# Graph messages made per source tile, summed over types in one bank per 512 target nodes

## The edit

For each source tile, one product of 512 columns now makes the messages of all four types at once (`term`: the state of 128 nodes is stationary, the four weight matrices move). VectorE adds the bias out of the bank, ScalarE makes the high half in fp16 and VectorE the low half; the weights are scaled beforehand by a power of two for each output feature, which is taken back when the sums are read. The adjacency products then have one message tile of one type as stationary operand and up to 512 targets moving, and the four types are summed in the same bank. The targets of a step are taken in seven chunks of three or four tiles; in the last one, two column ranges are separate products. For the last source tile, with 53 nodes, two types share the 128 rows. The count matrix is loaded in pieces (one chunk of targets, five source tiles) into a ring of four buffers. The gates work on a whole chunk. The terms of the next step, and in the last step the outputs, are issued between the products of the following chunk. The first step's terms are made beside the second SAGE pass. Type counts, type biases, the transposes of the state and the loops over tiles in the steps (now written out) are gone. A copy of the features goes to DRAM and back for the outputs.

```diff
+CHUNKS = [(0, 4), (4, 8), (8, 12), (12, 15), (15, 18), (18, 21), (21, Q)]
+NC7 = len(CHUNKS)
...
+GQ = 5
+NQG = Q // GQ
+SLOT_N = 4 * 2 * GQ * P
+RING = 4
...
+        def spans(c):
+
+            a, b = CHUNKS[c]
+            if b < Q:
+                return [(a, b, slice(0, P), slice(0, (b - a) * P))]
+            few = (b - a) * FEW
+            return [(a, b, slice(0, FEW), slice(0, few)), (a, b - 1, slice(FEW, P), slice(few, few + (b - a - 1) * REST))]
...
+            def load(g, u):
+
+                a, b = CHUNKS[g % NC7]
+                slot, done = ring[(g * NQG + u) % RING], s["a_loaded%d" % ((g * NQG + u) % RING)]
+                into = slot.rearrange("p (t d n) -> p t d n", t=4, d=2)
+                of = adj[a:b].rearrange("t p (d n) -> p t d n", d=2)
+                n = min(GQ, Q - 1 - u * GQ) * P
+                for d in range(2):
+                    sp.dma_start(into[:, 0:b - a, d, 0:n], of[:, :, d, u * GQ * P:u * GQ * P + n]).then_inc(done, 16)
+                if u == NQG - 1:
+                    for d in range(2):
+                        sp.dma_start(into[64 * d:64 * d + 64, 0:b - a, 0, n:n + P], of[0:64, :, d, (Q - 1) * P:Q * P])\
+                          .then_inc(done, 16)
...
+            for n in range(RING, PIECES):
+                sp.wait_ge(s["used"], n - RING + 1)
+                if n == ((STEPS - 1) * NC7 + 1) * NQG:
+                    sp.dma_start(featT, feat_dram).then_inc(s["feat_in"], 16)
+                load(*divmod(n, NQG))
...
+            def term(k, q):
+
+                if k < Q:
+                    pe.wait_ge(s["tln_copied"], q // 4 + 1)
+                else:
+                    pe.wait_ge(s["h_updated"], next(c for c, (a, b) in enumerate(CHUNKS) if q < b) + 1 + (k // Q - 1) * NC7)
+                if k >= 2:
+                    pe.wait_ge(s["t_tmp"], k - 1)
+                pe.matmul(B[:, 5 + 2 * (k % 2), 0:K * P], hT[:, q * P:(q + 1) * P], w[:, WET:WET + K, :]
+                          .rearrange("p k o -> p (k o)"), start=True, stop=True).then_inc(s["t_psum"], 1)
...
+                if g >= NS + 3:
+                    for i, q in enumerate((9, 11, 16, 18)):
+                        steps.setdefault(q, []).append((first_term, 4 * (g - NS - 3) + i))
...
+            LATE = Q - 4
+
+            def products(g, q):
+
+                t, c = divmod(g, NC7)
+                n = g * NQG + q // GQ
+                i, u = n % RING, q // GQ
+                if q % GQ == 0:
+                    pe.wait_ge(s["a_loaded%d" % i], 16 * sum(2 if m % NQG < NQG - 1 else 4 for m in range(i, n + 1, RING)))
+                edges = ring[i].bitcast(F8).rearrange("p (t d q r e) -> p t d q r e", t=4, d=2, q=GQ, e=2)
+                a0 = CHUNKS[c][0]
+                for part in range(2):
+                    for k in range(K if q < Q - 1 else 2):
+                        for a, b, r, at in spans(c):
+                            ins = pe.matmul(B[:, g % 2, at], terms(t, q)[part][:, k * P:(k + 1) * P],
+                                            edges[:, 0:b - a, k // 2 if q < Q - 1 else 0, q % GQ, r, k % 2],
+                                            start=q == 0 and part == 0 and k == 0 and r.start == 0,
+                                            stop=q == Q - 1 and part == 1 and k == 1 and r.stop == P)
+                if q % GQ == GQ - 1:
+                    ins.then_inc(s["used"], 1)
...
+            def gates(g):
+                c = g % NC7
...
+                if g:
+                    pe.wait_ge(s["h_updated"], g)
+                if g > (STEPS - 1) * NC7:
+                    pe.wait_ge(s["out_ready"], c)
+                z = width(c)
+                for bank, wi, wh in ((2, WIH, WHH), (3, WIH + 1, WHH + 1)):
+                    pe.matmul(B[:, bank, 0:z], w[:, wi, :], aT[:, 0:z], start=True, stop=False)
+                    for a, b, r, at in spans(c):
+                        ins = pe.matmul(B[:, bank, at], w[:, wh, :], h_tiles[:, a:b, r], start=False, stop=r.stop == P)
+                    ins.then_inc(s["gates_psum"], 1)
+                for a, b, r, at in spans(c):
+                    pe.matmul(B[:, 6, at], w[:, WHH + 2, :], h_tiles[:, a:b, r], start=True, stop=True)
+                pe.matmul(B[:, 4, 0:z], w[:, WIH + 2, :], aT[:, 0:z], start=True, stop=True).then_inc(s["gates_psum"], 1)
...
+            def beside(g):
+
+                t, c = divmod(g, NC7)
+                if g == 0:
+                    return {**{2 * i + 2: [(first_term, 20 + i)] for i in range(4)},
+                            12: [(turn_norm, NS - 1)], 17: [(first_term, Q - 1)]}
+                before = g - 1
+                steps = {3: [(gates, before)]}
+                if before < (STEPS - 1) * NC7:
+                    for i, q in enumerate(range(*CHUNKS[before % NC7])):
+                        steps[10 + 2 * i] = [(next_term, (before // NC7 + 1) * Q + q)]
+                else:
+                    steps[11] = [(output, before % NC7)]
+                    steps[16] = [(turn_output, before % NC7)]
+                return steps
+
+            for g in range(STEPS * NC7):
+                t, c = divmod(g, NC7)
+                if g >= 2:
+                    pe.wait_ge(s["a_copied"], g - 1)
+                steps = beside(g)
+                pe.wait_ge(s["t_ready"], (t + 1) * Q if c else t * Q + (LATE if t else 20))
+                if g == 1:
+                    pe.wait_ge(s["tout_done"], 2 * NS)
+                for q in range(Q):
+                    if c == 0 and q == (LATE if t else 20):
+                        pe.wait_ge(s["t_ready"], (t + 1) * Q)
+                    for step, of in steps.get(q, ()):
+                        step(of)
+                    products(g, q)
+            gates(STEPS * NC7 - 1)
+            output(NC7 - 1)
+            turn_output(NC7 - 1)
...
+            def summed(k):
+
+                dve.wait_ge(s["t_psum"], k + 1)
+                if k >= 2:
+                    dve.wait_ge(s["t_hi"], k - 1)
+                    dve.wait_ge(s["t_ready"], k - 1)
+                dve.tensor_tensor(ttmp[k % 2], B[:, 5 + 2 * (k % 2), 0:K * P], bet, ALU.add).then_inc(s["t_tmp"], 1)
+
+            def low(k):
+
+                dve.wait_ge(s["t_tmp"], k + 1)
+                dve.wait_ge(s["t_hi"], k + 1)
+                to, tmp = terms(k // Q, k % Q), ttmp[k % 2]
+                if k % Q < Q - 1:
+                    ins = dve.tensor_tensor(to[1], tmp, to[0], ALU.subtract)
...
+            for g in range(STEPS * NC7):
+                t, c = divmod(g, NC7)
+                update(g)
+                if t < STEPS - 1:
+                    make((t + 1) * Q + CHUNKS[c][0], (t + 1) * Q + CHUNKS[c][1])
+                else:
+                    output(c)
```

More of the change, by code:

```diff
@@ L90 @@
 F8 = mybir.dt.float8e4
+H_BOUND = 11.5
+EXPONENT = 0x7F800000
+CHUNKS = [(0, 4), (4, 8), (8, 12), (12, 15), (15, 18), (18, 21), (21, Q)]
+NC7 = len(CHUNKS)
+REST = P - FEW
+GQ = 5
+NQG = Q // GQ
+SLOT_N = 4 * 2 * GQ * P
+RING = 4
+PIECES = STEPS * NC7 * NQG
 U8 = mybir.dt.uint8
@@ L175, in dense_kernel, with terms @@
             .rearrange("p (b i c e) -> p b i c e", b=2, c=2 * QH, e=2)
[L177 to L181, removed]
+        featT = flat_rows
+        flat_blk = blk[:, :, :, :].rearrange("p a b n -> p (a b n)")
+        ring = [flat_blk[:, 2 * NP + i * SLOT_N:2 * NP + (i + 1) * SLOT_N] for i in range(RING - 1)] + [slots[:, 0:SLOT_N]]
+        slotf = slots[:, :].bitcast(F32)
+        ttmp = [slotf[:, SLOT_N // 2 + i * SC:SLOT_N // 2 + (i + 1) * SC] for i in range(2)]
+        bet = slotf[:, SLOT_N // 2 + 2 * SC:SLOT_N // 2 + 3 * SC]
+        TN = K * P
+        at_blk = 2 * NP + (RING - 1) * SLOT_N
+        half_at = lambda of, i: of[:, i * TN // 2:(i + 1) * TN // 2].bitcast(F16)
+        low_odd = [half_at(flat_rows, i) for i in range(12)]
+        low_odd += [flat_blk[:, at_blk + i * TN:at_blk + (i + 1) * TN].bitcast(F16) for i in range(7)]
+        low_odd += [half_at(work, i) for i in (0, 1, 2, 3, 14, 15)]
+        def terms(t, q):
+            at = [wide[:, q * UW + i * TN:q * UW + (i + 1) * TN].bitcast(F16) for i in range(3)]
+            return (at[2], low_odd[q]) if t % 2 else (at[0], at[1])
         meanT = [work[:, i * SC:(i + 1) * SC] for i in range(2)]
@@ L290, in _ @@
-            sp.wait_ge(s["stored"], 16 * NS)
+            sp.wait_ge(s["mean_ready"], 2 * NS)
+            for u in range(RING):
+                load(0, u)
+            sp.wait_ge(s["tln_copied"], NS)
+            sp.dma_start(feat_dram, hT).then_inc(s["feat_out"], 16)
+            for n in range(RING, PIECES):
[3 more added lines that the diff above has]
+                load(*divmod(n, NQG))
@@ L293, in _ @@
+            for c in range(NC7):
+                a, b = CHUNKS[c]
+                sp.wait_ge(s["out_ready"], c + 1)
+                full = min(b, Q - 1)
+                sp.dma_start(out[a * P:full * P, :].rearrange("(q p) f -> p q f", p=P), xr[:, a:full, :])\
+                  .then_inc(s["stored"], 16)
```

(157 more changed lines are left out.)

323 lines of the change are left out of this document (76 added, 247 removed).

## The program it belongs to

```python
h = features
for _ in range(3):
    t = jnp.einsum('nd,kod->kno', h, W_et) + b_et[:, None, :]
    msg = t[etypes, src]
    a = jax.ops.segment_sum(msg, dst, num_segments=n_nodes)
    h = _gru_cell(a, h, W_ih, b_ih, W_hh, b_hh)
gate = jax.nn.sigmoid(jnp.concatenate([h, features], axis=1) @ i_w.T + i_b)
return gate * (h @ j_w.T + j_b)
```

## The kernel as it stood

| What | Value |
|---|---|
| Median of 3 runs | 1553.9 us (1550.27 to 1554.53) |
| Profiled execution, its own time | 1554.28 us |
| Span of the profiled execution | 1552.5 us |
| TensorE (PE) busy | 1329.5 us, 86% of the span |
| VectorE busy | 602.5 us, 39% |
| ScalarE busy | 423.4 us, 27% |
| VectorE busy from 430 to 490 us (second SAGE pass) | 40.06 us of 60 |
| Mean granted TensorE clock | 0.978 of full speed |
| Adjacency products of the steps (L531) | 3750, 819.7 us busy |
| Loads of adjacency planes | 73 of 1600 KB, 6.9 us from issue to landing |
| DMA over the span | 173.32 MB, 112 GB/s |
| Largest share of the chain that ended last | PE 81%, of it L531 51% |

### One profiled run, no edit

The page is one execution under the profiler, slowest core; times in us unless marked ns, Lnnn a source line. Parts: engine busy times, 40 slices in busy tenths (PEclk is TensorE's granted clock), DMA queues, the critical chain, the costliest instruction groups (busy, mean ns, idle before and its releaser), DMA issues.

```text
span 1552.5 us, 25531 instructions
## 1 busy us (share of the span) xinstructions
PE 1329.5 (86%) x9675; PEld 771.7 (50%) x9675; DVE 602.5 (39%) x1506; ACT 423.4 (27%) x938; POOL 45.4 (3%) x32
## 2 busy tenths in 40 slices
PE   4243444599888899999999999999998999999996
PEld 3233433344444455555555655555555555555553
DVE  6799999758676211111111111111112111111113
ACT  0767999612123311111111111111112111111111
POOL 2800000000000000000000000000000000000000
PEclk9999999999999699999999999999999999999997
DMA  4223444420100333333331233333333333333301
GB/s 134 100 87 128 199 181 169 198 98 1 42 1 30 140 127 127 127 127 126 124 119 35 107 126 122 127 127 127 127 127 127 127 127 127 127 123 121 120 16 44
DMA packets 21162, 173.32 MB, mean 112 GB/s; under 512 B 2208, under 2 KB 5625, under 8 KB 8201
## 3 DMA queue, kind: packets, MB, share of 16 engines
q1 hardware_dynamic: 20329, 172.08, 29.1%
q0 software_dynamic: 800, 0.82, 0.2%
HBM read 129.89 MB, written 43.00 MB: 111 GB/s over the span
## 4 chain that ended last, share of the span: by engine, by line
PE 81%; DVE 10%; issue 3%; POOL 3%; ACT 1%; DVEq 1%; DMA 0%; SPq 0%; ACTq 0%
PE banks L531 51%; PE banks L366 5%; PE banks L491 4%; PE banks L492 4%; PE banks L546 4%; DVE d_work L985 3%; POOL d_wide L303 3%; PE banks L554 2%; PE banks L555 2%; DVE d_work L886 2%; DVE d_work L988 2%; PE banks L557 1%; PE banks L556 1%; PE banks L424 1%; PE banks L431 1%
## 5 line engine op out<-in xcount | busy, mean ns | idle before, releaser
L531 PE MATMUL banks<-d_wide,d_rows 128*128 128x512 fp8e4 (+1 forms) x3750 | 819.7, 376 | 1.0 <-ACT d_wide L758 1.0
L531 PEld LDWEIGHTS banks<-d_wide,d_rows 128*128 128x128 f16 x3750 | 369.8, 99 | 395.4 <-issue 1.3
L366 PE MATMUL banks<-d_work 64*128 64x63 f16 x3136 | 108.7, 237 | 138.0 <-DVE d_work L988 138.0
L1160 DVE SCALAR_TENSOR_TENSOR d_work<-banks,d_bias,d_work 128x128 f32<-128x128 f32 (+1 forms) x75 | 26.1, 347 | 498.6 <-ACT d_work L815 498.6
L662 ACT ACTIVATE d_blk<-banks 128x800 uint16<-128x800 f32 (+1 forms) x200 | 165.4, 827 | 39.5 <-PE banks L366 39.5
L814 ACT ACTIVATE d_work<-banks,d_brz 128x128 f32<-128x128 f32 (+1 forms) x75 | 27.4, 365 | 535.9 <-PE banks L557 535.9
L366 PEld LDWEIGHTS banks<-d_work 64*128 64x128 f16 x3136 | 90.3, 123 | 157.3 <-ACT d_wide L663 120.8
L886 DVE TENSOR_TENSOR d_work<-d_lanes,d_lane 128x2048 f16<-128x2048 int16 x100 | 121.0, 1210 | 0.0
L1152 DVE SCALAR_TENSOR_TENSOR d_blk<-banks,d_blk 128x128 f32 x72 | 21.0, 292 | 234.0 <-ACT d_blk L803 234.0
L803 ACT ACTIVATE d_blk<-banks 128x128 f32 x72 | 20.0, 278 | 247.6 <-PE banks L539 247.6
L546 PE MATMUL banks<-d_wide,d_w 128*128 128x128 f32 (+1 forms) x600 | 80.3, 277 | 0.0
(11 more groups left out here) (189 smaller groups left out, 1039.5 us busy)
## 6 DMA issues: line engine op xcount, KB each, us to landing
d_wide<-adj SPq DMA_DIRECT2D x73, 1600.0 KB, 6.9
adj<-d_blk SPq DMA_DIRECT2D x12, 3200.0 KB, 9.6
d_blk<-d_inv_dram SPq DMA_DIRECT2D x2, 1600.0 KB, 8.8
adj<-d_blk SPq DMA_DIRECT2D x1, 1600.0 KB, 14.4
out<-d_xr SPq DMA_DIRECT2D x6, 256.0 KB
d_w<-weights SPq DMA_DIRECT2D x1, 1088.0 KB
d_wide<-dst_r SPq DMA_DIRECT2D x2, 408.0 KB, 4.7
d_wide<-src_r SPq DMA_DIRECT2D x1, 408.0 KB, 4.8
```

The lines of the kernel that those rows point to most:

```text
L366: ins = pe.matmul(B[:, 2 * j + h, i * HQ:(i + 1) * HQ], oh_low[64 * h:64 * h + 64, buf, r // 2, :, r % 2], oh_high[64 * h:64 * h + 64, buf ...
L531: ins = pe.matmul(B[:, bank, 0:K * few], part[:, q, :], a4[:, :, :, q, 0:few], start=q == 0 and part is hi, stop=q == last_q and part is lo)
```

## Measured

Run time went down by 3.7%.

The changed kernel takes 1494.72 us (median of 4 runs, 1493.21 to 1497.63), against 1554.07 us (median of 4, 1550.27 to 1554.53) for the kernel before on the same chip: a ratio of 0.9626, 95% interval 0.9604 to 0.9647. It is faster by 59.3 us.

The account below looks back on a forecast made before the run. TensorE was taken to bound the kernel from about 525 to 1518 us, so only removed columns or gaps count; savings summed to 70 us, some given back, for 1488 us, between 1462 and 1530 us.

Parts of the forecast that it names:

- Changes of step: End of each step: TensorE waits, then runs gates at half speed; terms made beside the last chunks close this twice, 17 us.
- Adjacency products: Steps: 196 blocks times 3125 columns instead of 50 times 12,500, two per cent fewer, about 13 us in three steps.
- Transposes: Steps: the transposes of the state go, 72 times 0.11 us, 8 us saved.
- Messages and gates: Steps: message and gate columns stay the same; wider products save perhaps 4 us.
- Between SAGE and the steps: Type counts and biases go, products start on 20 finished source tiles; 25 us back where TensorE idles 11.5 us at low clock.
- The end: After the last step: output products move into it, but the last chunk of 437 nodes has a longer chain; 3 us saved.
- the 4 us that it held back: Given back for VectorE's 25 extra term pairs in the second SAGE pass and the four-slot ring possibly delaying single products.
- The feared loss: Steps: short adjacency packets miss 142 GB/s; TensorE waits one microsecond at each of 105 pieces, about 1590 us; slower 0.11.

## Review

### Why the prediction was right, and which of its terms was not

The forecast was 1488 us (1462 to 1530); measured were 1494.72 us, 59.3 us less than before. The reason given, that TensorE sets the time from the first adjacency product on and that only taken columns and closed gaps count, held: in every window of 20 us from 540 to 1460 us TensorE of the changed kernel is busy throughout. The main cause of the gain is that TensorE loses less time around the steps and has fewer instructions in them. No single part makes up most of it. The largest is that TensorE no longer stops at the two changes of step, about 16 us by the traces; then come 12.8 us between SAGE and the steps, 11.4 us of adjacency columns, 7.9 us of transposes and 7.8 us of messages and gates. Runs show the first and the third, and bear on the second; the others are read from the two traces.

**Changes of step: right.** The prediction read a wait at the end of a step and slow gates behind it, and expected 17 us from closing this twice; 16.2 us came. Before, 6.5 us lie between the gates of two tiles at each change. TensorE is idle for 5.0 of them and does the last tile's transpose and messages in the rest, about 1.0 us of work that is not saved by closing the gap, so the stop costs 5.5 us; the prediction took the whole gap for a wait. The gates behind it run at half speed (2.93 instead of 1.36 us), and the first products are slow by 0.8 us at the first change and 1.2 at the second. After, the products of two steps follow each other without a stop and the granted clock stays at 1.00. When such a stop was put back in the changed kernel at both changes (gates and terms of the last chunk of target tiles before the next step's first product), it took 1519.76 us instead of 1494.72: 25.0 us of the gain of 59.3 were lost again, 12.5 at each change, with TensorE idle for 8.4 of them. That stop is longer than the old one, so it shows the mechanism and an upper bound; the 16.2 us are from the two traces.

**Adjacency products: right in kind, a little high, and near by luck.** 13 us were expected from two per cent fewer columns. By the prediction's own price, 0.216 us for 512 columns, the 37,500 columns of three steps are 15.8 us and not 13. A product of 512 columns takes 0.216 us before and after, so the gain is in the count alone. With the last source tile's products doubled, which gives the columns of before, the changed kernel took 1510.13 us, 15.4 us more. About 4 us of these are paid back for more and narrower products, a cost that the prediction did not have (products of 384 columns take 0.1625 us each, those of 212 and 225 columns 0.0953 each by the trace): 259.8 us a step instead of 263.6, 11.4 us in three steps. The slip in the product and the missing cost nearly cancel.

**Transposes: right. Messages and gates: too low.** 72 transposes at 0.11 us are 7.9 us (8 expected). Messages and gates brought 7.8 us for three steps where 4 were expected: 2.0 us from 0.86 instead of 0.89 us of messages a tile, and 5.8 us from the gates. Nearly half of the latter is the last chunk: its three full tiles and the tile of 53 nodes, whose gates took 1.28 us where those of 128 nodes took 1.34, needed 5.30 us a step and need 4.42 in one piece.

**Between SAGE and the steps: the wrong step.** 25 us were expected from dropping type counts and biases and from starting on 20 finished source tiles; 12.8 came. The first product of the steps comes 4.4 us later than before, although 17.2 us of message products (the terms) were moved ahead of it, so 12.8 us were gained. (In two runs with the same code up to there it comes 2.7 us earlier, which would make 15.5.) The prediction counted the idle 11.5 us and the low clock there as time that goes with the type work and the later start, and this failed. With masks, counts and bias products left out of the kernel before, it took 1538.73 instead of 1553.39 us, and the first product came 14.8 us earlier by the edit: 10.8 us of bias products and an idle stretch of 3.9 us ahead of the second SAGE pass were gone. But the idle time at the end of SAGE was not: TensorE was idle for 16.9 of the last 40 us there, at a clock of 0.87 and 0.62. By the chain of waits that time belongs to the last SAGE chunks (reciprocals of 3.36 us, norms, transposes), and the changed kernel puts the splitting of terms into it: TensorE is still idle for 14 of the 40 us from 500 to 540, at a clock of 0.84 and 0.73. The prediction's sum also has no term for the scaling of the weights, which delays the second SAGE pass by about 2 us in three of the runs (by 4.8 us in the profiled execution); without it the time was 2.2 us lower by the medians, within the spread of the times. What is left for the earlier start is an estimate from these traces: 15.5 less the 14.8 of the type work, and the 2 of the scaling added back, leave about 3 us. No run changed the earlier start alone. When eight of the terms were moved behind the start of the steps, that start came 6.3 us earlier (9.0 in the traces, 2.7 of it a difference between the two executions from before), but the time stayed at 1495.48 us: 6.0 us of TensorE time for the terms were only moved, and a new wait of 1.5 us came.

**The end: nothing where 3 us were expected.** The end after the last gates is 9.3 us shorter, and the stop at the end of the last step cost 7.2 us before (5.6 and slow gates) and costs 1.0 after; but 15.9 us of outputs now lie inside the last step. That makes 0.4 us more.

The terms together, 16.2 + 11.4 + 7.9 + 7.8 + 12.8 - 0.4, are 55.7 of the 56.7 us between the two spans; 1.0 us stays open (rows given to 0.01 us recur 75 times here). The forecast, 66 us less, lies nearer to the 59.3 measured than its largest wrong term would make it, because of the 4 us that it held back and of the messages and gates that brought more.

**The feared loss: did not come.** The fear was that runs of 1280 bytes instead of 12.8 KB could not keep up. The packets went from 20,329 to 119,881, and the engine time of the whole queue from 42.0 to 47.9 us for each MB (share of the queue times 16 engines times span, by the MB moved). That mean holds traffic that did not change; from 560 to 840 us, where only adjacency is loaded, it is about 43 us before (DMA share 0.33, 123 GB/s) and 51 after (0.45, 141 GB/s), a fifth more. But no wait of TensorE on a piece stands in the trace. The waits of TensorE from 525 to 1510 us in the changed kernel (line, what ended the wait, us, times, longest):

```profile
PE banks L604 <- DVE d_blk L1221: 4.3, 1, 4.3
PE banks L573 <- DVE d_wide L1127: 2.7, 1, 2.7
PE banks L423 <- DVE d_blk L1053: 2.3, 1, 2.3
PE banks L612 <- DVE d_blk L1228: 1.4, 1, 1.4
PE banks L589 <- ACT d_work L816: 0.7, 1, 0.7
PE banks L481 <- DVE d_slots L1119: 0.4, 1, 0.4
```

All of them lie before the first adjacency product of the steps or after the last one.

### What to carry to other kernels

Where an engine is busy without gaps inside a stage, look at the seams between its rounds: the last tile of a round, its transposes and the split for the next round made a gap of 6.5 us, 5.0 of them idle, and a low clock behind it, and ordering the next round's sources so that the last chunk is needed last closed it. A reshaping of products to full width gives little by itself where the narrow ones already run at nearly the same time per column (0.86 instead of 0.89 us for the messages of a tile here). Before counting an idle stretch as the price of the work in it, leave that work out in a run, or ask which other chain ends at the same place: here the work went and the idle time stayed.

### What was not expected of the hardware

Runs of 1280 bytes instead of 12.8 KB cost the DMA engines only about a fifth more time for each MB within the steps, and a piece of 640 KB landed 5.5 us after its issue, where a plane of 1600 KB took 6.9. Products of 212 and 225 columns, each with its own load of the stationary operand, followed one another at 0.0953 us. By the 0.1625 us for 384 and the 0.2158 for 512 columns, their columns alone would take 0.0936 (an estimate), so the loads, 98 ns of busy time on average, added no more than 2 ns to each.
